# State-space stream: seven of 32 states' input products on GpSimd, with B rows broadcast from DRAM

**Profile.** How to read it: one execution, slowest core, us unless ns; L and a number is a source line. 1 busy time by engine, 2 the same in 40 slices (tenths; PEclk the granted TensorE clock), 3 DMA queues, 4 the chain that set the end, 5 groups by cost and what they waited for, 6 DMA issues and landing times. The chain is left out here.

```text
span 3117.5 us, 55217 instructions
## 1 busy us (share of the span) xinstructions
PE 2706.0 (87%) x21276; PEld 1693.2 (54%) x21276; DVE 2046.6 (66%) x4319; ACT 1568.3 (50%) x3069; POOL 1072.4 (34%) x784
## 2 busy tenths in 40 slices
PE   8986899988899799999998798798877999777798
PEld 5552455566676556666666566465643334325464
DVE  5568999935644555645565665466439999996545
ACT  4334788851523444444444555365457676643122
POOL 3211000001143344434443543154226777773000
PEclk9995899989899899999999899998999999998899
DMA  1000000001130200000000000000013344340000
GB/s 55 1 3 1 2 3 3 3 2 59 48 93 21 85 2 1 1 1 1 1 1 1 28 1 1 1 1 1 1 65 128 136 143 148 135 143 14 1 1 14
DMA packets 34228, 105.41 MB, mean 34 GB/s; under 512 B 3456, under 2 KB 14592, under 8 KB 33200
## 3 DMA queue, kind: packets, MB, share of 16 engines
q1 hardware_dynamic: 31952, 97.69, 9.0%
q0 software_dynamic: 2016, 4.19, 0.4%
HBM read 94.01 MB, written 7.86 MB: 33 GB/s over the span
## 5 line engine op out<-in xcount | busy, mean ns | idle before, releaser
L2002 POOL TENSOR_TENSOR many_probs<-many_probs,many_rinv 128x2048 f32<-128x2048 f32 (+7 forms) x128 | 269.6, 2106 | 361.7 <-DVE many_rinv L2038 361.7
L1005 DVE TENSOR_REDUCE heads_halfmax<-heads_qmajor 128x1 f32<-128x512 f32 x512 | 316.5, 683 | 32.7 <-PE heads_qmajor L866 29.3
L3384 DVE TENSOR_TENSOR_SCAN stream_state<-stream_decay,stream_state 128x512 f32<-128x512 f32 x256 | 307.3, 1240 | 0.6 <-issue 0.2
L970 ACT ACTIVATE weights<-heads_kmajor 128x1024 f32<-128x1024 f32 x256 | 259.4, 1027 | 71.6 <-PE heads_kmajor L878 65.4
L1975 ACT ACTIVATE many_probs<-many_score,many_negmax 128x1024 f32<-128x1024 f32 (+7 forms) x256 | 187.6, 738 | 173.6 <-DVE many_negmax L2022 173.6
L2022 DVE TENSOR_REDUCE many_negmax<-many_score 128x1 f32<-128x1024 f32 (+7 forms) x256 | 184.6, 752 | 111.6 <-PE many_score L1904 109.9
L3054 PE MATMUL stream_yacc<-stream_state,ident 128*128 128x512 f32 x512 | 249.0, 614 | 0.4 <-POOL stream_state L3346 0.4
L3216 ACT ACTIVATE stream_decay<-weights,mamba_negA 128x512 f32<-128x512 f32 x256 | 173.0, 689 | 112.3 <-DVE stream_state L3384 111.1
L3346 POOL TENSOR_TENSOR stream_state<-XN,stream_state 128x1024 f32<-128x1024 f32 x85 | 200.4, 2361 | 79.9 <-DVE stream_state L3384 79.6
L1912 PE MATMUL many_ring<-ident,many_probs 128*128 128x128 f32 x1152 | 174.4, 279 | 23.3 <-POOL many_probs L2002 6.5
L3375 DVE TENSOR_TENSOR stream_state<-stream_bspread,stream_du 128x1024 f32<-128x1024 f32 x128 | 154.2, 1204 | 45.2 <-POOL stream_du L3322 38.8
(11 more groups left out here) (555 smaller groups left out, 6001.1 us busy)
## 6 DMA issues: line engine op xcount, KB each, us to landing
XN<-mamba_crows SPq DMA_DIRECT2D x85, 512.0 KB, 3.6
stream_crow<-mamba_crows SPq DMA_DIRECT2D x43, 512.0 KB, 3.7
weights<-in_w_dram SPq DMA_DIRECT2D x1, 6148.0 KB, 17.4
weights<-in_w_dram SPq DMA_DIRECT2D x1, 4274.0 KB, 12.7
weights<-in_w_dram SPq DMA_DIRECT2D x1, 3296.0 KB, 10.9
swiglu_pairs<-swiglu_fetched SPq DMA_DIRECT2D x1, 2310.0 KB, 10.4
weights<-in_w_dram SPq DMA_DIRECT2D x1, 2112.0 KB, 8.1
swiglu_fetched<-swiglu_pairs SPq DMA_DIRECT2D x4, 528.0 KB, 6.7
```

The costliest lines, as they stand in the source:

```text
L970: nc.scalar.activation(probs_of(k).rearrange("p (a n) -> p a n", a=2), kmajor[:, at:at + 2, :], ACT.Exp, scale=SC).then_inc(exp_done, 1)
L1005: nc.vector.tensor_reduce(halfmax[:, g % 2, at, h % 2:h % 2 + 1], qmajor[:, (2 * n + j) % 3, :], AX, ALU.max).then_inc(max_done, 1)
L2002: nc.gpsimd.tensor_tensor(pair, pair, rinv[:, n % 4, :].unsqueeze(2).broadcast_to([P, 2, wide]), ALU.mult).then_inc(norm_done, 1)
L3384: nc.vector.tensor_tensor_scan(h[:, part(half)], decay[:, (2 * g + half) % DECAYS, :], h[:, part(half)], 0.0 if half == 0 else h[:, BANK - ...
```

**Starting point.**

| what | us |
|---|---|
| median of 3 runs | 3118.33 (3117.62 to 3118.83) |
| profiled execution | 3119.33, its span 3117.5 |
| scans of the stream (first to last start) | 2344.2 to 2813.8 |
| VectorE busy, whole span | 2046.6 (66%) |
| GpSimd busy, whole span | 1072.4 (34%) |
| TensorE busy, whole span | 2706.0 (87%) |

**Computes.**

```python
dt, Bm, Cm = (dbl[..., :R], dbl[..., R:R + N], dbl[..., R + N:])
delta = jax.nn.softplus(dt @ W_dt + b_dt)
A = -jnp.exp(A_log)
dA = jnp.exp(delta[..., None] * A)
dBx = delta[..., None] * Bm[:, :, None, :] * xp[..., None]
def step(h, inp):
    dAt, dBxt, ct = inp
    h = dAt * h + dBxt
    return (h, jnp.einsum('bdn,bn->bd', h, ct))
_, ys = lax.scan(step, h0, (dA.transpose(1, 0, 2, 3), dBx.transpose(1, 0, 2, 3), Cm.transpose(1, 0, 2)))
y = ys.transpose(1, 0, 2) + xp * Dp
y = y * jax.nn.silu(z)
```

**Patch.** In states 2, 4, 13, 15, 18, 20 and 31 of each pass, 28 of 128 in all, `enter` moves from VectorE to GpSimd. GpSimd issues it two states ahead, before the C product of the state that is then due. It reads a B row that a DMA has broadcast from DRAM to 128 partitions, into one of two buffers, instead of the PSUM tile that PE filled; PE's spread of those states is left out. For this the B rows are moved to DRAM together with the C rows.

```diff
--- before.py
+++ after.py
@@ -2862,6 +2862,9 @@
     K, J = NCH * NS, 2 * BATCH
     STATES, ROWS, DECAYS, LAG, AHEAD = 6, 3, 3, 5, 12
     PAD = TAPS - 1
+    BY_POOL = (2, 4, 13, 15, 18, 20, 31)
+    POOLED = [g for g in range(J * K) if g % K in BY_POOL]
+    SPREAD = [g for g in range(J * K) if g % K not in BY_POOL]
     spare = (s + 1) % 2 * WPART[0] + WIDTHS[s + 1]
     assert spare + (NCH + 3) * SEQ <= WCOLS
     sz = m.weights[:, spare:spare + NCH * SEQ].rearrange("p (c t) -> p c t", c=NCH)
@@ -2886,12 +2889,13 @@
         front = ph.ps("front", 1)
         (pad_clear, pick_done, select_done, front_done, front_kept, conv_ready, gate_ready, rest_done, mid_done,
          lo_done, moved, exp_done, soft_done, added, du_ready, b_done, in_done, dec_done, scan_done, hc_done, y_used,
-         skipped, gated, residual, out_done, back_kept, own_back, flip_done, fin) = (
+         pool_in, skipped, gated, residual, out_done, back_kept, own_back, flip_done, fin) = (
             ph.sem(x) for x in ("pad_clear", "pick_done", "select_done", "front_done", "front_kept", "conv_ready",
                                 "gate_ready", "rest_done", "mid_done", "lo_done", "moved", "exp_done", "soft_done",
                                 "added", "du_ready", "b_done", "in_done", "dec_done", "scan_done", "hc_done",
-                                "y_used", "skipped", "gated", "residual", "out_done", "back_kept", "own_back",
+                                "y_used", "pool_in", "skipped", "gated", "residual", "out_done", "back_kept", "own_back",
                                 "flip_done", "fin"))
+        b_loaded = [ph.sem(f"b_loaded{i}") for i in range(2)]
         c_loaded = [ph.sem(f"c_loaded{i}") for i in range(ROWS)]
         block = ph.block()
 
@@ -2924,6 +2928,11 @@
         def delta_of(j, ch):
             return delta[:, (NCH * j + ch) % 3, :]
 
+        def brow_of(i):
+            if i % 2 == 0:
+                return outT[:, 1, SEQ:2 * SEQ]
+            return outT[:, 1, 0:SEQ] if POOLED[i] // K < J - 1 else U[:, TPB:NT, :].rearrange("p t n -> p (t n)")
+
         def crow_of(g):
             return crow[:] if g % ROWS == 0 else crow_more[:, g % ROWS - 1, :]
 
@@ -2931,7 +2940,15 @@
         def _(sp):
             def move(n):
                 sp.wait_ge(front_kept, count(n - 1, "R1"))
-                sp.dma_start(crows[n], rows[NS:2 * NS, :]).then_inc(moved, 16)
+                sp.dma_start(crows[n], rows[0:2 * NS, :]).then_inc(moved, 16)
+            def load_b(g):
+                i = POOLED.index(g)
+                if g % K == BY_POOL[0]:
+                    sp.wait_ge(moved, 16 * (g // K + 1))
+                if i >= 2:
+                    sp.wait_ge(pool_in, i - 1)
+                sp.dma_start(brow_of(i), crows[g // K][g % NS:g % NS + 1, :].broadcast_to([P, SEQ])).then_inc(
+                    b_loaded[i % 2], 16)
             move(0)
             for g in range(J * K):
                 j, k = g // K, g % K
@@ -2939,8 +2956,10 @@
                     sp.wait_ge(moved, 16 * (j + 1))
                 if g >= ROWS:
                     sp.wait_ge(hc_done, g - ROWS + 1)
-                sp.dma_start(crow_of(g), crows[j][k % NS:k % NS + 1, :].broadcast_to([P, SEQ])).then_inc(
+                sp.dma_start(crow_of(g), crows[j][NS + k % NS:NS + k % NS + 1, :].broadcast_to([P, SEQ])).then_inc(
                     c_loaded[g % ROWS], 16)
+                if g + 2 in POOLED:
+                    load_b(g + 2)
                 if k == 26 and j + 1 < J:
                     move(j + 1)
 
@@ -3040,7 +3059,7 @@
                     pe.wait_ge(select_done, 1)
                 if g % K == 0:
                     pe.wait_ge(lo_done, g // K + 1)
-                pe.wait_ge(in_done, g)
+                pe.wait_ge(in_done, SPREAD.index(g))
                 for half in range(2):
                     last = nc.tensor.matmul(bspread[:, half, :], select[:, g % NS, :], BC3[:, g // K % 2, part(half)],
                                             start=True, stop=True)
@@ -3067,7 +3086,8 @@
                     lag(0, ch, half, range(NCH))
             for g in range(J * K):
                 j, k, n = g // K, g % K, g // K + 1
-                spread(g)
+                if g in SPREAD:
+                    spread(g)
                 if k % NS == 3 and g >= K // 2:
                     accumulate(g - LAG)
                     accumulate(g - LAG + 1)
@@ -3339,8 +3359,19 @@
             pool.wait_ge(lo_done, 1)
             soft_add(0, 0)
             weigh(0, 0)
+            def enter(g):
+                i = POOLED.index(g)
+                if g >= STATES:
+                    pool.wait_ge(y_used, g - STATES + 1)
+                pool.wait_ge(b_loaded[i % 2], 16 * (i // 2 + 1))
+                pool.wait_ge(du_ready, NCH * (g // K) + g % K // NS + 1)
+                nc.gpsimd.tensor_tensor(state[:, g % STATES, :], brow_of(i), du[:, g // K % 2, g % K // NS, :],
+                                        ALU.mult).then_inc(pool_in, 1)
+
             for g in range(J * K):
                 j, k, n = g // K, g % K, g // K + 1
+                if g + 2 in POOLED:
+                    enter(g + 2)
                 pool.wait_ge(c_loaded[g % ROWS], 16 * (g // ROWS + 1))
                 pool.wait_ge(scan_done, 2 * g + 2)
                 nc.gpsimd.tensor_tensor(state[:, g % STATES, :], crow_of(g), state[:, g % STATES, :],
@@ -3369,14 +3400,17 @@
                 j, ch = g // K, g % K // NS
                 if g >= STATES:
                     dve.wait_ge(y_used, g - STATES + 1)
-                dve.wait_ge(b_done, g + 1)
+                dve.wait_ge(b_done, SPREAD.index(g) + 1)
                 if g % NS == 0:
                     dve.wait_ge(du_ready, NCH * j + ch + 1)
                 nc.vector.tensor_tensor(state[:, g % STATES, :], bspread[:].rearrange("p a t -> p (a t)"),
                                         du[:, j % 2, ch, :], ALU.mult).then_inc(in_done, 1)
 
             def scan(g, half):
-                dve.wait_ge(in_done, g + 1)
+                if g in POOLED:
+                    dve.wait_ge(pool_in, POOLED.index(g) + 1)
+                else:
+                    dve.wait_ge(in_done, SPREAD.index(g) + 1)
                 dve.wait_ge(dec_done, 2 * g + half + 1)
                 h = state[:, g % STATES, :]
                 if half == 1:
@@ -3402,7 +3436,7 @@
             for g in range(J * K):
                 j, k = g // K, g % K
                 scan(g, 0)
-                if g + 1 < J * K:
+                if g + 1 in SPREAD:
                     enter(g + 1)
                 scan(g, 1)
                 if k == 18:
@@ -3431,7 +3465,7 @@
         Wd = kept("Wd", [P, 2, NCH * DI])
         corr = kept("corr", [P, 2, NCH, TAPS])
         outT = kept("outT", [P, 2, TOKENS])
-        crows = nc.dram_tensor("mamba_crows", [2 * BATCH, NS, SEQ], F32).ap()
+        crows = nc.dram_tensor("mamba_crows", [2 * BATCH, 2 * NS, SEQ], F32).ap()
         mamba_setup(nc, m, dram, s, w, m.Y, negA, Wconv, Wd, corr)
         mamba_stream(nc, m, s, w, m.Y, negA, Wconv, Wd, corr, outT, crows)
         mamba_gate(nc, m, w, outT)
```

**Effect.** The kernel now needs 0.56% more time.

The changed kernel took 3134.86 us, median of 6 runs (3133.73 to 3139.09), against 3118.66 us before: ratio 1.0056, interval 1.0045 to 1.0066. It is 16 us slower.

A forecast was written before the change was run, and what follows sets the result against it. The prediction took VectorE to set the stream's pace: 28 us saved by moved products less about 21 us of stalls waiting for GpSimd, so 7 us faster, 3111 us, range 3094 to 3127.

The forecast's parts named there:

- What bounds the stream: In the stream VectorE was taken to set the pace: busy 98.48 of 100 us, GpSimd only 73.26.
- Each moved product saves 1.0 us, 28 us in all: On VectorE, a product's 1.11 us less about 0.1 for back-to-back scan halves; 28 x 1.0 = 28 us could be gained.
- GpSimd comes late, some 21 us of stalls: VectorE waits for GpSimd: some 1.3 us each at states 13 and 15, nearly 4 at 31; about 21 over four passes.
- Around states 2 to 4 and 18 to 20 VectorE's closing work lets GpSimd catch up: At these states VectorE's own closing work was to give GpSimd time to catch up; no stall was counted there.
- PE and DMA at nothing: PE's dropped spreads and the extra DMA traffic of the B rows were put at nothing.

**Why the prediction was wrong.**

The forecast was 7 us faster, 3111 us; the kernel became 16 us slower, 3134.86 against 3118.66 us. The main cause is a collision that the sum did not hold: at the end of each chunk VectorE multiplies by the gate with both inputs in SBUF, and in the traces this instruction makes no headway while GpSimd runs one of its products (such a gate product ended 0.55 us after GpSimd's). Sixteen of them took 18.3 us before and 36.1 us after. With one of their inputs left in PSUM instead (for which TensorE's next use of that PSUM waits for the gate product), they took 0.68 us each and the changed kernel 3105.26 us; the unchanged kernel with the same edit took 3104.53 us. So with the collision taken out the move to GpSimd costs nothing that can be measured, and with it 16 us.

- *What bounds the stream: right.* VectorE is busy 463 of 470 us in the stretch of the scans before. When GpSimd's moved products were cut to a few tokens, the kernel fell to 3097.47 us, 0.9941 of the kernel before.
- *Each moved product saves 1.0 us, 28 us in all: nearly right.* A state without its product on VectorE takes 2.52 us instead of 3.42, so 0.90 us, 25 us in all. The two halves of one scan, back to back, cost about 0.2 us more than two halves with a product between them, not 0.1. The 0.1 was taken from rows that do not show it: that a record of two scans lasts 2.40 us, while the next product starts after 2.31, is an overlap of one record's end with the next one's start.
- *GpSimd comes late, some 21 us of stalls: right in mechanism, and in size partly by luck.* VectorE's scans waited 18.2 us for GpSimd and 1.8 for ScalarE. At state 31, behind three pieces of side work, the wait was 3.3 to 3.4 us in three passes (foreseen: nearly 4); in the later passes it was 1.2 us at state 13 and 0.9 at state 15 (foreseen: 1.3 each). The stalls that the forecast named add up to just under 20 us and not 21, and they came out as 16.3; the total was nearly met because another 3.3 us arose at states 2 and 18, where it had put none. With the products of states 13, 15 and 31 alone on GpSimd the kernel took 3125.29 us, 1.0032 of the kernel before: these states lose by themselves.
- *Around states 2 to 4 and 18 to 20 VectorE's closing work lets GpSimd catch up: this step failed.* GpSimd did catch up there but for 0.5 to 0.6 us in six places, and the closing work paid for it. The step took VectorE's closing work as a fixed length. Before, GpSimd had one C product to do during a close: it met the first of two gate products (1.86 us), and the second ran against an idle GpSimd (0.68 us alone). With its additional products GpSimd has work without a gap, and in six of eight closes both gate products wait, 2.7 us each at the median. That added 17.8 us and by itself turned the gain into a loss.
- *PE and DMA at nothing: nearly right.* VectorE's waits for PE rose by 2.3 us in the stretch of the scans. Those for PE's spread hang on the long closes: behind the first of them PE stood idle for 5.84 us, and its granted clock from 2410 to 2415 us was 0.58, against 1.00 in the run with the gate products' input in PSUM, where VectorE's waits for PE's spread fell from 7.1 to 0.3 us. One wait of 1.1 us on GpSimd was ended by a DMA; with GpSimd's moved products cut to 8 tokens all B rows' DMAs stayed, and VectorE showed no wait for one.

The terms that were sized came out as 25 saved against 20 waited, a gain of 5 us where 7 were forecast; of the 23 us between forecast and result, 17.8 are the term that was left out. It could have been read before: in the stretch of the scans the gate product was VectorE's third costliest group, with a mean of 1180 ns, while its least and its median were 676 and 684 ns, without a wait in front of it. Laid beside GpSimd's line, the seven long ones are those that overlap a GpSimd product, and the nine short ones overlap none. The Trainium skill's page "SBUF — State Buffer", section "Who interferes with whom", states this: a VectorE instruction with two SBUF inputs contends with a GpSimd instruction that reads SBUF, and one with at most one SBUF input, outside the modes that use two ports, does not. The trace agrees on both halves: 2.7 us at the median against 0.68 for the gate product from SBUF, and 0.678 to 0.683 us for all 16 with one input in PSUM.

**What to carry to other kernels.**

Before work goes from VectorE to GpSimd, look at every VectorE instruction that will run beside it for two SBUF inputs, and compare least and largest duration of the same shape: here a spread of 0.68 to 1.86 us was a collision already there, and with more work on GpSimd these instructions took twice as long in all. Where one input can stay in PSUM, try leaving it there; here that edit alone gave 12 us, more than the 7 that the move was forecast to give. And an engine that gets work at fixed places is to be followed through its own side work first: the product that lay behind three side jobs cost more in waiting (3.3 us) than it saved (0.9 us).

**What the runs showed of the hardware.**

- The collision goes both ways, but not evenly. A gate product with both inputs in SBUF that started while GpSimd was at work ended 0.55 us after GpSimd's instruction, nearly as if it had begun only then (1.86 us in place of 0.68); GpSimd's next instruction, issued while a gate product stood in wait, took 2.80 us in place of 2.36, in six closes.
- VectorE's scans and input products, with one input in PSUM and one in SBUF, ran beside the busier GpSimd without any change: 1238 against 1240 ns and 1199 against 1204 ns on average.
- TensorE's granted clock fell behind long closes of VectorE. Behind the first close before, TensorE had idled 4.26 us, the clock from 2415 to 2420 us was 0.50 (1.2 of 2.4 GHz), and four matmuls took 3.62 us that at 1.00 take 1.88.
- The first scan began between 2338.5 and 2344.2 us in five traces, though the layers ahead of it are the same (the sixth also cleared the states first, and began at 2345.9). Differences of a few us in one stage are better read as the length of that stage than from the whole time.
